# Norms that also project, a pipelined pass over the latents, and counts of experts summed on TensorE

**Profiler page.** The page is one execution under the profiler, slowest core; times in us unless marked ns, Lnnn a source line. Parts: engine busy times, 40 slices in busy tenths (PEclk is TensorE's granted clock), DMA queues, the critical chain, the costliest instruction groups (busy, mean ns, idle before and its releaser), DMA issues. The chain is left out here.

```text
span 1974.6 us, 36124 instructions
## 1 busy us (share of the span) xinstructions
PE 1620.2 (82%) x10831; PEld 1055.6 (53%) x10929; DVE 1050.6 (53%) x3441; ACT 875.0 (44%) x1300; POOL 326.2 (17%) x560
## 2 busy tenths in 40 slices
PE   3279999988999998479999999997356999944597
PEld 2134444444444444457777777775354888842364
DVE  5546666766767665344434444344554565545232
ACT  4145555555555555224444444443442444431232
POOL 2211111112111111110000100000340000011445
PEclk9689999999999999559999999999667999957899
DMA  2433334433344430401101011010001111070222
GB/s 83 101 60 53 54 55 60 59 53 47 55 60 61 57 47 1 102 17 50 48 38 48 32 48 48 38 48 17 0 0 44 44 42 49 19 256 22 99 76 68
DMA packets 91955, 106.55 MB, mean 54 GB/s; under 512 B 11912, under 2 KB 74554, under 8 KB 90742
## 3 DMA queue, kind: packets, MB, share of 16 engines
q1 hardware_dynamic: 80886, 86.35, 21.4%
q10 hardware_dynamic: 7808, 11.54, 1.6%
q0 software_dynamic: 3072, 6.44, 0.9%
HBM read 71.39 MB, written 33.95 MB: 53 GB/s over the span
## 5 line engine op out<-in xcount | busy, mean ns | idle before, releaser
L930 DVE CUSTOM_DVE_ANT_0 masked<-ps_s,mask_bf 128x512 bf16<-128x512 f32 x512 | 344.5, 689 | 151.6 <-PE ps_s L609 95.6
L1448 DVE SCALAR_TENSOR_TENSOR x_sb<-e_ps_y,weight,x_sb 128x128 f32 x512 | 144.2, 344 | 283.2 <-PE e_ps_y L1266 283.2
L1266 PEld LDWEIGHTS e_ps_y<-w,e_hid 128*128 128x128 f32 x2048 | 248.2, 192 | 57.7 <-issue 34.7
L1266 PE MATMUL e_ps_y<-w,e_hid 128*128 128x128 f32 x2048 | 249.3, 275 | 0.0
L1366 ACT ACTIVATE e_hid<-e_ps_h,b 128x512 f32<-128x512 f32 x256 | 173.9, 687 | 166.4 <-PE e_ps_h L1253 159.6
L609 PE MATMUL ps_s<-k_st,q_st 128*128 128x512 bf16 x416 | 159.8, 384 | 72.8 <-DVE m_win L930 40.0
L1253 PE MATMUL e_ps_h<-xlnT,w 128*128 x448 | 210.8, 593 | 0.0
L633 PE MATMUL ps_p<-q_st,k_st 128*128 128x256 bf16 x1048 | 200.5, 273 | 0.0
L822 ACT ACTIVATE probsT<-ps_p 128x1024 f32<-128x1024 f32 x130 | 133.2, 1024 | 90.7 <-PE ps_p L633 89.9
L822 ACT ACTIVATE xln<-ps_p 128x1024 f32<-128x1024 f32 x132 | 135.2, 1025 | 81.8 <-PE ps_p L633 81.0
L633 PEld LDWEIGHTS ps_p<-q_st,k_st 128*128 128x128 bf16 x1048 | 102.8, 98 | 84.8 <-issue 0.8
(11 more groups left out here) (334 smaller groups left out, 2590.7 us busy)
## 6 DMA issues: line engine op xcount, KB each, us to landing
k_st<-k_parts SPq DMA_DIRECT2D x128, 128.0 KB
sorted_x<-e_empty SPq DMA_DIRECT2D x16, 528.0 KB
xln<-sorted_x SPq DMA_DIRECT2D x24, 264.0 KB, 2.9
k_parts<-key_parts SPq DMA_DIRECT2D x16, 384.0 KB
q_st<-q_parts SPq DMA_DIRECT2D x32, 192.0 KB
ctx_sb<-in_ctx SPq DMA_DIRECT2D x17, 256.0 KB, 15.2
e_rows<-in_ctx SPq DMA_DIRECT2D x16, 256.0 KB, 3.0
v_scratch<-e_v_out ACTq DMA_DIRECT2D x16, 256.0 KB, 2.0
```

What stands on the lines that cost most here:

```text
L930: dve.tensor_tensor_reduce(masked[:, j % 2, :], ps_s[j % 2][:], mask_bf[:, j // 4, wi, :], 1.0, NO_MAX, ALU.add, ALU.max, m_win[:, c:c + 1 ...
L1266: mm = pe.matmul(ps_y[e % 2][:, t, :], hid[:, e % 2, half, t * P:(t + 1) * P], w2[:, e, half, :], start=(half == 0), stop=(half == 1))
L1448: dve.scalar_tensor_tensor(x_t, ps_y[e % 2][:, t, :], w_t, x_t, ALU.mult, ALU.add).then_inc(y_added, 1)
```

**Timings so far.**

| what | value |
|---|---|
| time, median of three | 1979.79 us (1976.41 to 1980.92) |
| profiled execution: time, span | 1976.26 us, 1974.6 us |
| PE, DVE, ACT, POOL busy | 82%, 53%, 44%, 17% of the span |
| norm 1, then router's logits: first statistics, logits' end | 792.3, 833.9 us |
| norm 2 over the latents: first statistics | 1377.9 us |
| loop over the latents: first statistics, last move by ACT | 1398.7, 1483.7 us |
| norm 3, then gate's logits: first PE turn, logits' end | 1737.0, 1765.9 us |
| route: first maximum on DVE, positions written | 1765.9, 1800.6 us |
| shared expert: first matmul, last sum on DVE | 1802.4, 1856.9 us |
| routed experts: first rows asked for by SP | 1868.4 us |
| granted PE clock: norm 1 and logits; latents' loop; norm 3 and logits; route; shared | 0.53; 0.68; 0.50; 0.50; 0.89 of full speed |

**Computes.**

```python
x = x + L0_xattn(ctx, layernorm(x), ...)
h = layernorm(x)                                   # norm 1
combine = top4_softmax(h @ router_w + router_b)    # 16 experts
x = x + L0_ffn(h, combine, ...)
# layer 1, cross attention: x is normed twice, with eps = 1e-5 each time
ln = layernorm(layernorm(x)) * ln_l_g + ln_l_b     # norm 2, latents
q, k, v = ln @ W_q, (ln @ W_kv)[:128], (ln @ W_kv)[128:]
qn, kn = rmsnorm(q, q_gamma), rmsnorm(k, k_gamma)  # by head of 64
x = x + attention(qn, [k of context, kn], [v of context, v]) @ W_out + b_out
# layer 1, mixture of experts
h = layernorm(x)                                   # norm 3
logits = h @ gate_w                                # 32 experts, top 1
hs = h * sigmoid(max(logits))
order = argsort(argmax(logits))                    # rows sorted by expert
x = x + swiglu_shared(h) + swiglu_of_its_expert(hs)
```

**Modification.** Norms 1 and 3 project the logits themselves: PE projects a group of four tiles right behind the turn of the next group. Norm 2 as a stage goes away: both norms of the latents are taken at once from one variance, with the root of v (1 + eps) + eps squared in the place of that of v + eps. The latents' loop becomes straight code (four passes), in which each engine's list puts the statistics, roots, scaling and turning of pass g + 1 inside pass g. In the route, PE sums the experts' counts and each token's rank over the earlier tiles in accumulation groups; ACT scales the rows by the score, POOL writes the token numbers. The list of tiles per expert is made at the end of the shared expert's stage. That stage becomes straight code, with two buffers for the hidden values and for the output, and its down projection runs one chunk behind. The diff, cut to its core:

```diff
@@ layer_norm @@
+            if logits is not None:
+                dve.wait_ge(projected, tiles // 4)
...
+            for g in range(tiles // 4 + 1):
+                if g < tiles // 4:
                     pe.wait_ge(normed, g + 1)
                     pe.wait_ge(normed_act, 3 * (g + 1))
                     if g >= 2:
...
                     for t in range(4):
                         mm = pe.transpose(pt[g % 2][:, t, :], dst[:, 4 * g + t, :], ident[:])
                     mm.then_inc(turned, 1)
+                if g and logits is not None:
+                    pe.wait_ge(moved, g)
+                    if g == 1 and weights_loaded is not None:
+                        pe.wait_ge(weights_loaded[0], 16 * weights_loaded[1])
+                    for t in range(4 * g - 4, 4 * g):
+                        mm = pe.matmul(logits[:, t, :], transposed[:, t * P:(t + 1) * P], weights[:], start=True, stop=True)
+                    mm.then_inc(projected, 1)
...
@@ l0_router @@
-            for t in range(NT):
-                mm = pe.matmul(ps_l[:, t, :], xlnT[:, t * P:(t + 1) * P], rw[:], start=True, stop=True)
-            mm.then_inc(s_logit, 1)
...
@@ l1_latents (new; its steps are those of l1_project for the latents, each over both halves) @@
+            row_roots(0)
+            for g in range(GROUPS):
+                if g + 1 < GROUPS:
+                    row_roots(g + 1)
+                head_roots(g)
...
+            turn_rows(0)
+            for g in range(GROUPS):
+                project(g)
+                if g + 1 < GROUPS:
+                    turn_rows(g + 1)
+                turn_normed(g)
...
+            move_rows(0)
+            for g in range(GROUPS):
+                square(g)
+                move_values(g)
+                if g + 1 < GROUPS:
+                    move_rows(g + 1)
+                move_normed(g)
...
+            def row_stats(g):
+                for h in HALVES:
+                    for i in range(GT):
+                        s.mark(dve.bn_stats(stats[:, h, i, :], x_sb[:, tile_of(g, h, i), :]))
+                    s.settle()
+                    for i in range(GT):
+                        s.mark(dve.bn_aggr(mv[:, h, i, :], stats[:, h, i, :]))
+                    s.settle()
+
+                    dve.tensor_scalar(var[:, h, :], mv[:, h, :, 1], 1.0 + EPS, EPS * EPS, ALU.mult, ALU.add).then_inc(
+                        sem[h]["var_ready"], 1)
...
+            row_stats(0)
+            norm_rows(0)
+            for g in range(GROUPS):
+                if g + 1 < GROUPS:
+                    row_stats(g + 1)
+                mean_squares(g)
+                if g + 1 < GROUPS:
+                    norm_rows(g + 1)
+                norm_heads(g)
...
@@ l1_route @@
+            pool.tensor_copy(sent[:, :, 2 * E:].bitcast(I32), token[:].broadcast_to([P, NT, WIDE - 2 * E])).then_inc(
+                tokens_set, 1)
...
             for t in range(NT):
-                mm = pe.matmul(ps_l[:, t, :], xlnT[:, t * P:(t + 1) * P], gate[:], start=True, stop=True)
-            mm.then_inc(logits, 1)
-            pe.wait_ge(hot_ready, 1)
-            pe.wait_ge(consts, 6)
+                mm = pe.matmul(ps_n[:], ones[:], hot[:, t, :], start=(t == 0), stop=(t == NT - 1))
+            mm.then_inc(sized, 1)
+
             for i in range(2):
-                pe.matmul(ps_r[:, i * HALF:(i + 1) * HALF, :], below[:], hot[:, i * HALF:(i + 1) * HALF, :],
-                          start=True, stop=True)
-                mm = pe.matmul(ps_c[:, i * HALF:(i + 1) * HALF, :], ones[:], hot[:, i * HALF:(i + 1) * HALF, :],
-                               start=True, stop=True)
-            mm.then_inc(counted, 1)
+                pe.matmul(ps_r[i][:], below[:], hot[:, i * HALF:(i + 1) * HALF, :], start=True, stop=False)
+                last = (i + 1) * HALF - 1
+                for back in range(1, last + 1):
+                    lo = max(i * HALF, back)
+                    mm = pe.matmul(ps_r[i][:, lo - i * HALF:, :], ones[:], hot[:, lo - back:last + 1 - back, :],
+                                   start=False, stop=(back == last))
+            mm.then_inc(ranked, 1)
...
+            for t in range(NT):
+                act.activation(sent[:, t, 0:E], sent[:, t, 0:E], ACT.Copy, scale=score[:, t:t + 1]).then_inc(rows_scaled, 1)
...
-            dve.wait_ge(scored, 1)
-            s.mark(dve.tensor_tensor(sent[:, :, 0:E], sent[:, :, 0:E], score[:].unsqueeze(2).broadcast_to([P, NT, E]),
-                                     ALU.mult))
-            s.mark(dve.tensor_copy(sent[:, :, 2 * E:].bitcast(I32), token[:].broadcast_to([P, NT, WIDE - 2 * E])))
-            dve.wait_ge(counted, 1)
-
-            s.mark(dve.tensor_copy(before[0][:], ps_c[:]))
-            s.settle()
-            step, cur = 1, 0
-            while step < NT:
-                s.mark(dve.tensor_copy(before[1 - cur][:, 0:step, :], before[cur][:, 0:step, :]))
-                s.mark(dve.tensor_tensor(before[1 - cur][:, step:, :], before[cur][:, step:, :],
-                                         before[cur][:, 0:NT - step, :], ALU.add))
-                s.settle()
-                cur, step = 1 - cur, step * 2
-            s.mark(dve.tensor_copy(size[:], before[cur][:, NT - 1, :]))
-            s.settle()
-
-            s.mark(dve.tensor_scalar(end[0][:], num_f[:], float(P), None, ALU.mult))
-            s.settle()
-            s.mark(dve.tensor_tensor(mark[:, 0:E1, :], size[:].unsqueeze(2).broadcast_to([P, E1, NT]),
+            dve.wait_ge(sized, 1)
+
+            s.mark(dve.tensor_tensor(mark[:, 0:E1, :], ps_n[:].unsqueeze(2).broadcast_to([P, E1, NT]),
                                      end[0][:].unsqueeze(1).broadcast_to([P, E1, NT]), ALU.is_gt))
...
+            s.mark(dve.tensor_copy(ends[:], end[at][0:1, :]))
+            s.mark(dve.tensor_tensor(first_of[:], end[at][:], tiles_of[:], ALU.subtract))
+            s.settle()
+            s.mark(dve.tensor_scalar(first_of[:], first_of[:], float(P), None, ALU.mult))
+            s.settle()
+            dve.wait_ge(ranked, 1)
+            for i in range(2):
+                of = slice(i * HALF, (i + 1) * HALF)
+                s.mark(dve.tensor_tensor(places[:, of, :], ps_r[i][:],
+                                         first_of[:].unsqueeze(1).broadcast_to([P, HALF, E1]), ALU.add))
+            s.settle()
+            s.mark(dve.tensor_tensor(places[:], places[:], hot[:], ALU.mult))
+            s.settle()
+            s.mark(dve.tensor_reduce(slot[:], places[:], AX, ALU.add))
+            s.settle()
+            s.mark(dve.tensor_copy(position[:], slot[:]))
...
@@ l1_shared (the halves' bodies are as before, hid and ps_y now by c % 2) @@
+            for c in range(CHUNKS + 1):
+                if c < CHUNKS:
+                    for bank, off, free, seen in ((ps_g, 0, g_sb, g_ps), (ps_u, I1, hid_ready, u_ps)):
+                        pe.wait_ge(free, c * 2)
+                        for half in range(2):
+                            pe.matmul(bank[:, half, :], wgu[:, off + half * P:off + (half + 1) * P],
+                                      xlnT[:, c * CH:(c + 1) * CH], start=True, stop=True).then_inc(seen, 1)
+                if c:
+                    d = c - 1
+                    pe.wait_ge(hid_ready, d * 2 + 2)
+                    if d >= 2:
+                        pe.wait_ge(y_added, d - 1)
+                    for t in range(CT):
+                        for half in range(2):
+                            mm = pe.matmul(ps_y[d % 2][:, t, :], hid[:, d % 2, half, t * P:(t + 1) * P], wd[:, half, :],
+                                           start=(half == 0), stop=(half == 1))
+                    mm.then_inc(y_ps, 1)
...
+            for c in range(CHUNKS):
+                for half in range(2):
+                    act.wait_ge(g_ps, c * 2 + half + 1)
+                    act.wait_ge(hid_ready, c * 2)
+                    act.activation(act_g[:, half, :], ps_g[:, half, :], ACT.Silu).then_inc(g_sb, 1)
...
+            s = Steps(dve, steps)
+            dve.wait_ge(numbered, 1)
+            s.mark(dve.tensor_copy(tile_num_f[:], tile_num[:]))
+            s.settle()
+            s.mark(dve.tensor_tensor(past, ends[:].unsqueeze(1).broadcast_to([1, 2 * TP, E1]),
                                      tile_num_f[:].unsqueeze(2).broadcast_to([1, 2 * TP, E1]), ALU.is_le))
...
@@ build_program @@
-            layer_norm(nc, "ln2", x_sb, xln, NT)
-            l1_project(nc, "l_", ident, lat_gain, lat_shift, wkv, gk, latents=(xln, wq, gq, qbd, klT, vl))
+            l1_latents(nc, x_sb, ident, lat_gain, lat_shift, wkv, gk, wq, gq, qbd, klT, vl)
...
-            layer_norm(nc, "ln3", x_sb, sent[:, :, 0:E], NT, xlnT, ident, [(wgu_loaded, wgu_loads), (wd_loaded, wd_loads)])
+            ends = a.sb("ends", [1, E1])
+            with ExitStack() as routing:
+                gate_logits = Alloc(nc, routing).ps("gate_logits", [P, NT, E1])
```

(243 more changed lines are left out.)

67 lines of the change are left out of this document (22 added, 45 removed).

**Effect.** The edit saved 3.6% of the run time.

The changed kernel takes 1908.17 us (median of four runs, 1904.91 to 1910.37), the kernel before 1978.66 us in the same sessions: a ratio of 0.9642, with a 95% interval of 0.9621 to 0.9664. The forecast was 1911 us. The profiled execution took 1906.04 us, its span is 1904.4 us, 70.2 us under that of before.

The account below looks back on a forecast made before the run. Where the change acts, chains of waiting stages, not an engine's throughput, were taken as the bound. Latents 39, norms and logits 15, route 8 and shared expert 8 sum to 70, less 1 to 2 for fetching: 1911 us, range 1892 to 1928.

Parts of the forecast that it names:

- Latents: Latents' part: norm 2's stage goes and the loop's passes get shorter, together about 39 us saved.
- the norm that goes: Latents: norm 2 as a stage, 1377.9 to 1398.7 in the table, goes away, saving 20.8 us.
- the overlap: Latents' loop: with the next rows already turned, three shorter periods give 18 to 19 us.
- the period of a pass: Latents' loop: projection begins once its own banks are moved, so the period falls from 19.85 to about 13.7 us.
- Logits inside the norms: Norms 1 and 3: logits put between the turns make PE the limit of the norm's second half; 15 us for both.
- 9.5 and 3.5: Logits in the norms: the router starts 9.5 us earlier, and the gate likewise saves 3.5 us.
- the 2 us on top: Logits in the norms: more saved if denser work brings the clock up, within the 15 us for both.
- Route: Route stage: about 18 of 34.7 us on DVE go, but PE must stream columns; saves 5 to 11, say 8 us.
- PE's part: Route: PE streams 16,900 columns, 14 us at half clock or 7 us at full.
- Shared expert: Shared expert: table load per chunk and down projection's wait go; a chunk falls from 6.43 to about 5.4 us; saves 8.
- Fetching straight code: Straight code throughout the change: fetching it costs some 1 to 2 us of the 70 us sum.
- the worst case: Straight code: forty stalls of 2.0 us eat all gains, ending near 1990 us; slower by over 0.2% given 0.03.

**Why the prediction was right, and where it was not.**

The time was forecast as 1911 us and measured as 1908.17, and the reason given holds: stages that one engine's chain holds add up, so what leaves a chain leaves the end. The main cause of the gain is the latents' part, 32.6 of 70.2 us: a norm stage less (19.1 us) and passes that overlap (13.6 us). Undone one at a time, the parts give back about what the two traces show: with the old latents alone the kernel took 1938.4 us (30 us more), with the logits behind the norms 1923.4 (15 more), with the old route 1921.9 (14 more). The shared expert's part was not undone by itself.

- Latents, forecast 39 us, measured 32.6: the norm that goes, forecast 20.8, gave 19.1 (one norm and straight code, without overlap: 93.3 us in place of 112.4), and the overlap, forecast 18 to 19, gave 13.6. The step that failed is the period of a pass, "about 13.7 us": passes came 17.3, 15.5 and 15.9 us apart, 48.8 us in all where 41.1 was forecast. A pass works on two halves of its rows, and the forecast followed the first half's chain alone, from the trace of before. It left out what the new lists put into that chain: DVE scales the next rows when the heads' first root is there. From POOL's start on that root to DVE's use of it now takes 4.96 us in place of 2.93, which over three passes is 6.1 of the 7.7 us that are missing. The rest, about 1.6 us, lies in PE's turns and projections, some of them at half clock where the pass that the forecast was read from had full clock, or the reverse. With DVE's order swapped, the next rows scaled ahead of the sums of squares, the root was used at once (2.94 us), and the part took 80.1 us all the same: the next limits stood close behind. The next projection then followed PE's turns of the second half, whose rows had waited 1.57 us for POOL's second root, and it ran partly at half clock. Which of these two holds it most is not settled.
- Logits inside the norms, forecast 15 us, measured 11.0 + 4.8 = 15.8. PE became the limit of the norm, at half clock (a granted 0.50), as the sum had it. But the terms are 9.5 and 3.5; the 2 us on top stood for a clock that might come up, and it did not. In its place a group of logits and a turn took 2.46 us together on PE, where the terms make it 1.73 + 0.97 = 2.70. That 15 was met is in part luck.
- Route, forecast 5 to 11 us, measured 13.8. PE's part was put at 14 us at half clock or 7 at full, and took 10.0 us (counts 1.0, ranks 8.8 from 1724.9 to 1733.7 us, of which 3.3 at half clock and 5.5 at full). DVE's busy time fell from 33.7 to 14.7 us, about the 18 us forecast. The step that failed is that PE's whole part was taken off this gain, as if DVE stood still meanwhile: DVE worked out the experts' tiles in 4.7 us of it and waited only 5.5 us for PE. (By its own terms the low end was also 18 - 14 = 4, not 5.)
- Shared expert, forecast 8 us, measured 5.0. From the positions to the last sum took 47.1 us in place of 56.3, or 9.2 less: a chunk came down to 4.7 us from 6.4, where 5.4 was forecast, and the first sum came 2.8 us later, as PE now projects the second chunk ahead of it. The step that failed is the tacit one that the last sum ends the stage. POOL's 32 scatters, 1.26 us apart, end it now, 9.6 us behind that sum where it was 5.0; with four of them left out the next stage asked for its rows 5 us earlier or more.
- Fetching straight code, forecast 1 to 2 us lost and 80 us in the worst case: the latents' first statistics show one pause of 1.3 us, and the passes no others of note. That such a pause is a fetch is not shown.

The two stages that the change leaves alone, the first layer's experts and the routed experts, are 3.8 us shorter together in the profile; the routed experts took 101.5 to 104.2 us in all changed kernels against 106.2 before. No experiment isolates that. The misses of the latents and the shared stage (9.4 us) were made up by the route (5.8 us) and by this (3.8 us): that the sum came out closer than its terms is luck.

**What to carry to other kernels.**

When passes are made to overlap, write down each engine's list in its new order and follow the chain through all of them; the period is not the old chain with the moved work taken out. Where a stage ends in a transfer per tile, count those transfers against the new length before a faster engine is paid for. Work that stands between an engine's wait and its longest burst can take the low clock in that burst's place: look at the granted clock of both before reordering it away.

**What the hardware showed.**

PE's clock was low behind most of its waits in the latents' passes, and what stood there paid for it. In the changed kernel PE waits 3.86 us ahead of the rows' turns; the eight turns take 2.34 us, and the eight weight loads of the next projection 0.97. With the next rows scaled earlier on DVE the rows' turns stand ahead of the wait and take 1.04 us, PE waits 3.63 us ahead of the heads' turns, and the loads take 1.60 to 1.83 us. The second and third pass ran at a granted 0.89 and 0.79 of full speed in the changed kernel, at 0.84 and 0.71 with the rows scaled earlier, and at 0.67 with passes one behind another. The Trainium skill, page TensorE: Matmul & The Clock Gate, section HAM oscillation — how this bites in real kernels, describes matmul bursts that each start at the low clock because PE waits between them; most of these passes agree.

One scatter on POOL took 2.23 us in place of 0.96, from 1785.98 us, while DVE ran the 2.28 us comparison of two on-chip operands that makes the list of tiles. Where the list was made in the route again, no scatter took over 1.19 us. The Trainium skill, page GPSIMD Engine Reference, section 8. Key points, says that POOL contends with DVE instructions that have two on-chip (SBUF) inputs; these two runs agree.
